# First layer of a four-layer kernel: the value convolution moved from VectorE to TensorE

## What was changed

The value projection and its convolution become matmuls that add up in PSUM. ScalarE scales the value weights by each of the four taps, TensorE turns the four scaled copies, and per bank one matmul for the unshifted tap and six for the shifted ones (three taps, two sequences of 256 tokens) accumulate. ScalarE's tap product and VectorE's three fused steps for V are gone, and SiLU reads V from PSUM. Orders change: GpSimd clears all row tiles early and makes the rate table once both reciprocals are done; ScalarE bends the values before the roots; VectorE quantises three of four blocks before the reciprocals; TensorE turns four value sets before the first scatter.

```diff
@@ -352,7 +352,7 @@
         def sb(n, shape):
             return local.enter_context(nc.sbuf_tensor(f"l0p_{n}", shape, F32))
 
-        conv = [sb(f"conv{j}", [P, BANKS, 2, L]) for j in range(3)]
+        conv = [sb(f"conv{j}", [P, BANKS, 2, L]) for j in (Q, K)]
         square = [sb(f"square{i}", [P, B, L]) for i in range(2)]
         norm = sb("norm", [P, 2, L])
         soft, rates = sb("soft", [P, 3, 2, L]), sb("rates", [P, 2, L])
@@ -362,6 +362,8 @@
         LEVELS, ROUND, LIMIT = 127.0, 1.5 * 2.0 ** 23, 1e4
         near, far = (local.enter_context(nc.psum_tensor(f"l0p_{n}", [P, BANKS, CH], F32)) for n in ("near", "far"))
         bank_of = {K: near, Q: far, V: near}
+        scaledT, by_tap = sb("scaledT", [P, TAPS, P]), sb("by_tap", [D, TAPS, P])
+        tap_bank = far[:, 3, :]
         stats, mean_var = sb("stats", [P, NT, 6]), sb("mean_var", [P, NT, 2])
         std, rstd, eps_col = sb("std", [P, NT]), sb("rstd", [P, NT]), sb("eps_col", [P, 1])
 
@@ -411,12 +416,12 @@
                 fast.draw_rates(order)
                 pool.nop().then_inc(rates_drawn, 1)
                 fast.clear_halves(K, 1)
+                fast.clear_halves(V, 2)
+                fast.clear_halves(Q, 3)
                 pool.wait_ge(rates_ready, 1)
+                pool.wait_ge(inverted, 2)
                 nc.gpsimd.tensor_tensor(rate_wide[:, :, :, :], rep(rates[:, 1, :].rearrange("p (c l) -> p c l", l=CK), 2, 8),
                                         rep(rep(fast.w_mask[:, :, 0], 1, NCK), 3, CK), ALU.mult).then_inc(widened, 1)
-                pool.wait_ge(widened, 1)
-                fast.clear_halves(V, 2)
-                fast.clear_halves(Q, 3)
                 fast.draw_scan(order)
 
             @block.tensor
@@ -426,6 +431,18 @@
                     for c in chunks:
                         nc.tensor.matmul(bank_of[j][:, c, :], weights, core.xnT[:, c * CH:(c + 1) * CH],
                                          start=True, stop=True).then_inc(raw[j], 1)
+
+                def project_values():
+                    for c in range(NC):
+                        nc.tensor.matmul(near[:, c, :], by_tap[:, 0, :], core.xnT[:, c * CH:(c + 1) * CH],
+                                         start=True, stop=False, skip_group_check=True)
+                        for back in range(1, TAPS):
+                            for t in range(CH // L):
+                                first = c * CH + t * L
+                                last = nc.tensor.matmul(near[:, c, t * L + back:(t + 1) * L], by_tap[:, back, :],
+                                                        core.xnT[:, first:first + L - back], start=False,
+                                                        stop=back == TAPS - 1 and t == CH // L - 1, skip_group_check=True)
+                        last.then_inc(raw[V], 1)
 
                 def turn_set(j, bank, s):
                     for n in range(4):
@@ -482,6 +499,9 @@
                     project(K, [c])
                     if c + 2 < NC:
                         turn_x(c + 2)
+                pe.wait_ge(x_taken, NC)
+                nc.tensor.transpose(tap_bank[:, 0:P], fast.project[:, V, :, :].rearrange("p h d -> p (h d)"),
+                                    core.eye[:, :]).then_inc(weights_turned, 1)
                 for r in range(2):
                     for half in range(2):
                         for quad in range(4):
@@ -491,16 +511,25 @@
                                                     core.xnT[:, b * L:(b + 1) * L], start=half == 0, stop=half == 1)
                 last.then_inc(rates_made, 1)
                 pe.wait_ge(rates_read, 1)
-                project(Q)
+                project(Q, range(NC - 1))
+                pe.wait_ge(weights_scaled, 1)
+                for back in range(TAPS):
+                    last = nc.tensor.transpose(tap_bank[:, back * P:(back + 1) * P], scaledT[:, back, :], core.eye[:, :])
+                last.then_inc(taps_turned, 1)
+                pe.wait_ge(taps_kept, 1)
+                project(Q, [NC - 1])
                 pe.wait_ge(convolved[K], BANKS)
-                project(V)
+                project_values()
                 pe.wait_ge(norms_drawn, 1)
                 pe.wait_ge(convolved[Q], BANKS)
                 sum_squares(0)
                 sum_squares(1)
+                pe.wait_ge(fast.cleared, 4)
+                pe.wait_ge(v_ready, 4)
+                turn_values(range(4))
                 scatter_norms(0, 0)
                 scatter_norms(0, 1)
-                pe.wait_ge(convolved[V], 1)
+                turn_values(range(4, 6))
                 pe.wait_ge(rates_drawn, 1)
                 pe.wait_ge(rates_ready, 1)
                 for at in range(4):
@@ -511,20 +540,16 @@
                     last = nc.tensor.matmul(near[:, 0, P + c * H:P + (c + 1) * H], rate_wide[:, c, :, :].rearrange("p s l -> p (s l)"),
                                             fast.token_sel[:, :, :, 0].rearrange("p g h -> p (g h)"), start=True, stop=True)
                 last.then_inc(rates_moved, 1)
-                pe.wait_ge(fast.cleared, 4)
-                pe.wait_ge(convolved[V], BANKS)
-                turn_values(range(2))
                 scatter_norms(1, 0)
-                turn_values(range(2, 4))
+                turn_values(range(6, SETS))
                 scatter_norms(1, 1)
-                turn_values(range(4, SETS))
                 pe.wait_ge(rates_kept, 2)
                 turn_keys(range(SETS))
 
             @block.scalar
             def _(act):
-                def tap(j):
-                    for bank in range(BANKS):
+                def tap(j, banks=range(BANKS)):
+                    for bank in banks:
                         act.wait_ge(raw[j], bank + 1)
                         nc.scalar.mul(conv[j][:, bank, :, :].rearrange("p t l -> p (t l)"), bank_of[j][:, bank, :],
                                       fast.tap_last[:, j:j + 1]).then_inc(tapped[j], 1)
@@ -543,9 +568,9 @@
                     nc.scalar.sqrt(norm[:, i, :], far[:, i, 0:L]).then_inc(rooted, 1)
 
                 def bend_values(g):
-                    act.wait_ge(convolved[V], 2 * (g + 1))
+                    act.wait_ge(raw[V], 2 * (g + 1))
                     for half in range(2):
-                        own = conv[V][64 * half:64 * half + 64, 2 * g:2 * g + 2, :, :].rearrange("p n t (c l) -> p (n t) c l", l=CK)
+                        own = near[64 * half:64 * half + 64, 2 * g:2 * g + 2, :].rearrange("p n (t c l) -> p (n t) c l", t=2, l=CK)
                         nc.scalar.activation(fast.half(V, half, slice(4 * g, 4 * g + 4)), own, ACT.Silu).then_inc(v_ready, 1)
 
                 def root_x(c):
@@ -573,24 +598,35 @@
                 tap(K)
                 act.wait_ge(rates_made, 1)
                 nc.scalar.copy(soft[:, 0].rearrange("p r l -> p (r l)"), far[:, 0, :]).then_inc(rates_read, 1)
-                tap(Q)
+                act.wait_ge(weights_turned, 1)
+                for back in range(TAPS):
+                    tap_of = fast.tap_last[:, V:V + 1] if back == 0 else fast.taps[:, V, TAPS - 1 - back:TAPS - back]
+                    last = nc.scalar.mul(scaledT[:, back, :], tap_bank[:, 0:P], tap_of)
+                last.then_inc(weights_scaled, 1)
+                tap(Q, range(BANKS - 1))
+                act.wait_ge(taps_turned, 1)
+                nc.scalar.copy(by_tap[:, :, :].rearrange("p t f -> p (t f)"), tap_bank).then_inc(taps_kept, 1)
+                tap(Q, [BANKS - 1])
                 act.wait_ge(rate_in, 1)
                 nc.scalar.activation(soft[:, 1], soft[:, 1], ACT.Exp).then_inc(rate_soft, 1)
                 act.wait_ge(rate_soft, 1)
                 nc.scalar.activation(soft[:, 1], soft[:, 1], ACT.Ln, bias=1.0).then_inc(rate_soft, 1)
-                tap(V)
                 silu(0, K)
                 silu(1, Q)
+                bend_values(0)
+                bend_values(1)
                 root(0)
                 root(1)
-                bend_values(0)
-                bend_values(1)
+                def take_values(sets):
+                    for s in sets:
+                        act.wait_ge(v_turned, s + 1)
+                        nc.scalar.copy(four_chunks(fast.v_toks, s), near[:, 2 + s % 2, :].rearrange("p (c f) -> p c f", f=P)).then_inc(v_kept, 1)
+
+                take_values(range(6))
                 act.wait_ge(rates_moved, 1)
                 nc.scalar.copy(fast.state_rate[:, :, :, :].rearrange("p a r c -> p (a r c)"), near[:, 0, 0:P]).then_inc(rates_kept, 1)
                 nc.scalar.copy(fast.token_rate[:, :, 0, :], near[:, 0, P:P + NCK * H].rearrange("p (c h) -> p c h", h=H)).then_inc(rates_kept, 1)
-                for s in range(SETS):
-                    act.wait_ge(v_turned, s + 1)
-                    nc.scalar.copy(four_chunks(fast.v_toks, s), near[:, 2 + s % 2, :].rearrange("p (c f) -> p c f", f=P)).then_inc(v_kept, 1)
+                take_values(range(6, SETS))
                 for s in range(SETS):
```

(13 more changed lines are left out.)

## The computation

```python
def short_conv(x, w):                      # w: 4 taps for each of 128 features
    xT = jnp.transpose(x, (0, 2, 1))
    y = lax.conv_general_dilated(xT, w[:, None, :], window_strides=(1,), padding=[(KSZ - 1, 0)],
                                 feature_group_count=x.shape[-1], ...)
    return jnp.transpose(y + xT, (0, 2, 1))

q = l2norm(jax.nn.silu(short_conv(hidden_states @ Wq.T, cq)).reshape(b, l, H, HD))
k = l2norm(jax.nn.silu(short_conv(hidden_states @ Wk.T, ck)).reshape(b, l, H, HD))
v = jax.nn.silu(short_conv(hidden_states @ Wv.T, cv)).reshape(b, l, H, HD)
lr = jax.nn.softplus(hidden_states @ Wlr.T + BASE_LR).reshape(b, l, H, 2)
```

## Where the time went without the edit

| | |
|---|---|
| median of 3 runs | 849.83 us (847.84 to 853.25) |
| the profiled execution: its time, its span | 847.49 us, 845.9 us |
| busy, share of the span | PE 657.1 us (78%), PEld 521.7 us (62%), DVE 614.4 us (73%), ACT 356.9 us (42%), POOL 357.9 us (42%) |

### Profiler output for the unedited kernel

How to read it: one execution, slowest core, us unless ns; L and a number is a source line. 1 busy time by engine, 2 the same in 40 slices (tenths; PEclk the granted TensorE clock), 3 DMA queues, 4 the chain that set the end, 5 groups by cost and what they waited for, 6 DMA issues and landing times. The chain is left out here.

```text
span 845.9 us, 19639 instructions
## 1 busy us (share of the span) xinstructions
PE 657.1 (78%) x7281; PEld 521.7 (62%) x7289; DVE 614.4 (73%) x1705; ACT 356.9 (42%) x844; POOL 357.9 (42%) x515
## 2 busy tenths in 40 slices
PE   5496999999977475899999988454999920986996
PEld 3296777777765354677777768352888810453775
DVE  7995677777767564787777775287538964898985
ACT  4843122222222154667766753255325610764321
POOL 4440344444450545555656605504755772110211
PEclk9787799999999596899999999876889965996999
DMA  3001200000000402990000025400739613100001
GB/s 61 1 0 39 76 3 3 3 3 2 4 3 2 86 1 66 236 132 11 9 9 9 9 74 143 124 18 27 222 99 261 210 50 110 36 0 1 6 14 32
DMA packets 61924, 46.48 MB, mean 55 GB/s; under 512 B 16993, under 2 KB 55346, under 8 KB 61842
## 3 DMA queue, kind: packets, MB, share of 16 engines
q1 hardware_dynamic: 58066, 37.60, 18.3%
q0 software_dynamic: 3776, 7.78, 2.6%
HBM read 31.89 MB, written 18.71 MB: 60 GB/s over the span
## 5 line engine op out<-in xcount | busy, mean ns | idle before, releaser
L1862 ACT ACTIVATE l1a_weights<-l1a_score,l1a_low_top 128x128 f32<-128x128 f32 (+1 forms) x256 | 89.4, 424 | 25.9 <-DVE l1a_low_top L1894 23.5
L1894 DVE TENSOR_REDUCE l1a_low_top<-l1a_score 128x2 f32<-128x512 f32 (+1 forms) x96 | 66.1, 688 | 42.3 <-PE l1a_score L1771 25.4
L1714 POOL TENSOR_TENSOR l1a_q_of<-l1a_q_rows,l_quad_of 128x1024 fp32r<-128x1024 f32 x32 | 59.6, 1894 | 33.7 <-ACT l1a_q_rows L1851 33.7
L1912 DVE COPY l1a_weightsT<-l1a_flip 128x512 f32<-128x512 f32 x96 | 65.4, 681 | 0.6 <-PE l1a_flip L1806 0.5
L1768 PE MATMUL l1a_score<-l1a_k_rows,l1a_q_of 128*128 128x128 f32 (+1 forms) x256 | 51.9, 306 | 11.4 <-ACT l1a_weights L1862 8.9
L1806 PE MATMUL l1a_flip<-eye,l1a_weights 128*128 128x128 f32 x384 | 58.5, 276 | 0.6
L1383 POOL DMA_INDIRECT l_done<-l2e_done,l2r_rows x47 | 46.4, 987 | 25.8 <-DVE l2e_done L2828 15.4
L1768 PEld LDWEIGHTS l1a_score<-l1a_k_rows,l1a_q_of 128*128 128x128 f32 x256 | 37.6, 198 | 25.5 <-ACT l1a_weights L1862 19.3
L1806 PEld LDWEIGHTS l1a_flip<-eye,l1a_weights 128*128 128x128 f32 x384 | 46.7, 143 | 3.0 <-issue 0.6
L3238 POOL TENSOR_TENSOR l3t_h<-l3t_level,l3t_scale 128x704 f32<-128x704 f32 x8 | 11.1, 1385 | 73.5 <-DVE l3t_level L3349 58.6
L929 POOL TENSOR_TENSOR l0s_shared<-l0s_own,l0s_grown 128x512 f32<-128x512 f32 x16 | 17.2, 1073 | 55.1 <-DVE l0s_by_tokens_in L1038 43.6
(11 more groups left out here) (591 smaller groups left out, 1978.3 us busy)
## 6 DMA issues: line engine op xcount, KB each, us to landing
l2e_w<-l2e_joined SPq DMA_DIRECT2D x47, 192.0 KB, 3.1
l1e_w<-l1e_joined SPq DMA_DIRECT2D x23, 256.0 KB, 3.2
l_rows<-l1r_rows SPq DMA_DIRECT2D x2, 1472.0 KB, 17.3
l2e_joined<-in_l_wgu SPq DMA_DIRECT2D x1, 2048.0 KB, 10.6
l2e_mixed<-l_done SPq DMA_DIRECT2D x8, 256.0 KB, 5.3
l_rows<-l1r_rows SPq DMA_DIRECT2D x1, 1483.5 KB, 10.8
l2r_rows<-l_rows SPq DMA_DIRECT2D x1, 1105.0 KB
l2r_rows<-l_rows SPq DMA_DIRECT2D x1, 1040.0 KB, 7.3
```

Of the source, the lines that this page charges most:

```text
L1714: nc.gpsimd.tensor_tensor(q_of[i][:, 4 * g:4 * g + 4, :], rep(q_rows[:, g, :], 1, 4), rep(lat.quad_of[:, 0, 0:4], 2, L), ALU.mult).then_in ...
L1862: last = nc.scalar.activation(weights[s % 2][:, n * width:(n + 1) * width], score[s % 2][:, n * width:(n + 1) * width], ACT.Exp, bias=low_ ...
L1894: nc.vector.tensor_reduce(low_top[:, s % 2, 0:len(heads)], score[s % 2][:, :].rearrange("p (h k) -> p h k", k=key_tiles * P), AX.X, ALU.ma ...
L1912: nc.vector.tensor_copy(weightsT[s % 4][:, :], flip[s % 2][:, :]).then_inc(moved, 1)
```

## On the chip

Run time went down by 0.91%.

The changed kernel takes 841.71 us (median of 8 runs, 840.56 to 843.51) against 848.51 us (8 runs, 846.59 to 853.25) for the kernel before. The ratio estimated from all these runs is 0.9909, 95% interval 0.9887 to 0.9931, so 7.7 us of 848.5 us are gained; the two medians by themselves are 6.8 us apart. The profiled execution of after took 842.23 us and has a span of 840.7 us; before it was 847.49 and 845.9 us.

A forecast was written before the change was run, and what follows sets the result against it. VectorE's queue was taken to bound the first layer's projection stage, then a new chain from GpSimd's rate table. 849.8 us less 4.5 us (stage end) and 3 us (TensorE's clock) gave 842.3 us, range 838 to 848.

The forecast's parts named there:

- an earlier end of the first layer's projection stage: Projection stage before the scan: ends near 72 us instead of 77.0 us, counted as 4.5 us gained of 8.97.
- TensorE's clock behind the barrier at its end: Scan's first loads, 7.10 us at clock 0.50 before: clock should mostly stay up, giving back some 3 us.
- VectorE's queue sets the end: First layer's projection stage: VectorE, busy almost without a gap, ends it; removing 8.97 us alone would give 67.5 us.
- a filler: Projection stage before the reciprocals: three quantise blocks fill VectorE until about 47 us, so nothing is lost.
- the values on TensorE take 14.8 us and are hidden: Value projection: one full and three nearly full passes, 24.5 to 39.3 us, mostly while TensorE was idle.
- the slower case: Value matmuls at half clock, 29.6 us; later work slips about 12 us, time near 855 us; slower by over 1%: 0.07.
- the reciprocals are done at 51 us: Projection stage, after square sums and three quantise blocks: nothing is lost up to the reciprocals, put at 51 us.
- from there GpSimd's rate table binds: After the second reciprocal: table takes 3.86 us to 54.9 us, then 32 rate matmuls take 5.30 us to 60.2 us.
- the stage ends near 72 us: End of the projection stage: rate matmuls until 60.2 us, then some 11.5 us of remaining work; not 67.5 us.
- the chain behind them: Behind the rate matmuls: two scatters, two value sets and eight key sets, some 11.5 us against 13.3 us before.
- the clock behind the barrier gives back some 3 us: Scan's first loads: with keys ending close to the barrier, the clock stays up for most of their 7.10 us.

## Afterwards

### Why the prediction was right in its time and wrong in some of its steps

The forecast was 842.3 us and a gain of 7.5 us, in two parts: 4.5 us from an earlier end of the first layer's projection stage and 3 us from TensorE's clock behind the barrier at its end. Measured were 841.71 us and a gain of 7.7 us by the ratio, 6.8 us by the medians. The two parts were there, but in other sizes: in the profiled executions the barrier opened 3.0 us earlier (74.0 for 77.0 us), and what follows it up to the scan's second chunk ran 5.3 us faster. One part was 1.5 us too large and the other 2.3 us too small, so it is in part luck that the sum came out. The 3.0 us are good to about 1 us, since the old kernel and the two that only add idle matmuls behind TensorE's last real work opened the barrier at 77.0, 77.7 and 75.9 us.

**The main cause of the outcome is TensorE's granted clock at the barrier, and the earlier end of the stage comes second.** Before, TensorE idled 5.63 us before the barrier and ran the scan's first loads at 0.50 for 7.10 us; after, it idled 0.97 us and ran them at 1.00 in 3.70 us. The change shortened the idling because VectorE has one quantise block left at its end and not three, while TensorE's own queue now reaches almost to the barrier. Both directions were tried. With idle matmuls alone added to the old kernel, so that TensorE waited 0.67 us, the loads ran at full clock and the ratio was 0.9961 (0.9936 to 0.9986), a gain of 3.3 us. With 3.41 us of VectorE work added before the barrier of the new kernel, TensorE waited 4.37 us, the loads ran at half clock, and the time rose by some 9.7 us; in the profile the step of the second chunk came 9.3 us later, of which the later barrier is 4.6 us and the clock 4.7 us. In all eight profiled executions the stretch from the barrier to that step, with the same matmuls in it, goes with the granted clock: 13.7 to 13.8 us in three at 0.88, 15.2 us in one at 0.78, and 18.5 to 19.1 us in four at 0.54 to 0.56. The Trainium skill, page "TensorE: Matmul & The Clock Gate", Part 1, says that "the default state is throttled, and activity releases the throttle"; these runs agree, with the loads at 0.50 after idle times of 4.37 us and more, and at 1.00 after 0.97 us and less. Between them lies a kernel with 18 idle matmuls and 1.42 us of idling, where the clock fell inside the loads and nothing was gained (ratio 0.9998).

Point by point:

- **That VectorE's queue sets the end, so that taking the twelve value steps (8.97 us) out of it would put its end at 67.5 us: wrong.** With the twelve steps left out of the old kernel and nothing else moved, VectorE waited 6.91 us for the first root, ended at 76.50 us as before, and the ratio was 1.000. A queue without gaps was read as a chain; the early steps mostly filled a wait. What makes the removal count is that three quantise blocks, 10.2 us, run in that wait, two of them taken from the end of the queue; this is read from the two timelines, and no run moved the blocks alone. The forecast had that move in its account, but as a filler, not as what carries the gain.
- **That the values on TensorE take 14.8 us and are hidden: held.** They ran from 25.46 to 39.45 us, 14.0 us, at clock 1.00, and VectorE never waited for them. So the slower case, values at half clock and a kernel near 855 us, did not arise.
- **That the reciprocals are done at 51 us: 1.9 us too early; they ended at 52.93 us.** VectorE began the query convolution 2.16 us later than before (29.47 for 27.31 us). Of this, 0.98 us lay already in the start of the key convolution ahead of it, which differs from execution to execution (15.4 to 16.7 us in the eight). The rest came from two rate steps, 0.42 us each when undisturbed: before, one of them was slowed, to 1.99 us, beside GpSimd's clear of the K tile; now both are, to 1.60 us and 1.99 us, since GpSimd clears the tiles of V and Q right behind that of K. In the five traces where GpSimd clears K alone there, that convolution begins at 27.2 to 28.2 us; in the three where it clears all, at 29.2 to 29.6 us.
- **That from there GpSimd's rate table binds: the wrong link.** The table ended at 56.96 us, and the rate matmuls began at 58.30 us, after TensorE's own work. TensorE's queue (scatters, turns, rate matmuls, keys) ran from 51.38 us to the end. With both second scatters moved ahead, VectorE's wait of 4.82 us went away and VectorE was done 5.9 us earlier, but the barrier moved by 1.1 us only and the ratio was 0.9934 (0.9909 to 0.9959), no better than 0.9909; TensorE's clock fell earlier in the scan's first chunk there and took the 1.1 us back.
- **That the stage ends near 72 us: mis-sized by about 1.5 us.** VectorE was done at 73.50 us and the last key copy at 73.69 us. The rate matmuls began 3.4 us later than forecast, 1.9 us from the reciprocals and 1.3 us from TensorE's work ahead of them, in which the first scatters ran partly at half clock (5.41 us for 3.70 us). They then took 3.73 us where 5.30 us had been taken, and the chain behind them 11.8 us where 11.5 us were forecast.
- **That the clock behind the barrier gives back some 3 us: mis-sized.** The loads alone gave 3.4 us; the first chunk behind them gave 1.9 us more, which the sum did not have.

One part of the change that the forecast passed over turned out to be needed: GpSimd's rate table and clears had to leave the time of the quantise blocks. With GpSimd's order put back in the new kernel the three blocks took 20.7 us instead of 10.2 us, and the kernel was slower than the old one, ratio 1.0039 (1.0021 to 1.0057). The Trainium skill, page "SBUF — State Buffer", section "Who interferes with whom", says of the port pair that VectorE in its two-port modes shares with GpSimd that whoever issues first gets it for the whole instruction and the other fully blocks; the run agrees, with a VectorE step of 0.49 us lasting 4.00 us beside a GpSimd operation of 3.86 us that began 0.14 us before it. That this step runs in such a mode is not seen in the rows.

### What to carry to other kernels

Before work is taken off a queue that looks full, ask what its next step waits for: if that wait stays, the work was only filling it, and a gain has to come from other work moved into its place. Look at the idle time of TensorE before every barrier and at the clock of the rows behind it; an engine that everybody waits for a few microseconds later may cost more by its clock than by the wait. Put GpSimd's SBUF work beside VectorE steps like the fused taps here, which read PSUM and took 0.74 us each with and without a clear beside them, and not beside SBUF-to-SBUF steps like the quantise steps, which went from 0.43 us to 1.99 us beside clears.

### What the runs showed of the hardware that was not expected

TensorE kept its full clock over the barrier and through the loads after idle times of 0.67 to 0.97 us in the four kernels that had such a short gap, and lost it, for a shorter time, only 6.6 to 8.5 us behind the barrier. It lost it after 1.42 us of idling once, about 1.2 us into loads that move only 64 columns each. Once lost at the barrier, it came back only late in the scan's first chunk: before the change the stretch from 84.1 to 95.0 us is at 0.52, and that from 95 to 98 us, behind a 512-column matmul and five idle matmuls that the kernel holds there, at 1.00. A barrier that opened 5.8 us later could so leave the scan's second chunk only 0.53 us later.
